# Two-layer graph attention with a merged feed-forward block: in the edge passes TensorE transposes a tile five tiles ahead of the step, not six

**Trace summary.** How to read it: one execution, slowest core, us unless ns; L and a number is a source line. 1 busy time by engine, 2 the same in 40 slices (tenths; PEclk the granted TensorE clock), 3 DMA queues, 4 the chain that set the end, 5 groups by cost and what they waited for, 6 DMA issues and landing times. The chain is left out here.

```text
span 3015.7 us, 40978 instructions
## 1 busy us (share of the span) xinstructions
PE 2626.2 (87%) x11205; PEld 1799.2 (60%) x11205; DVE 2491.3 (83%) x5677; ACT 1690.6 (56%) x4291; POOL 1233.7 (41%) x1138
## 2 busy tenths in 40 slices
PE   6999999788888099999988888861899999979996
PEld 5777777333433078888864333420788888746665
DVE  7989998699999366677757999994988888379997
ACT  3545555277777433333323777783777788525554
POOL 0012220577776133333317877752333333014443
PEclk8999999899999599999999999985899999989999
DMA  8989999588887488887756888865999999469999
GB/s 319 343 306 317 319 320 348 186 241 238 246 236 208 125 271 277 271 267 262 263 199 213 241 244 242 238 188 187 380 359 351 348 350 345 136 184 250 250 251 156
DMA packets 321184, 789.72 MB, mean 262 GB/s; under 512 B 53838, under 2 KB 54384, under 8 KB 310746
## 3 DMA queue, kind: packets, MB, share of 16 engines
q1 hardware_dynamic: 220440, 540.20, 51.3%
q0 software_dynamic: 98064, 243.10, 33.0%
q10 hardware_dynamic: 2452, 3.79, 0.4%
HBM read 469.66 MB, written 329.28 MB: 265 GB/s over the span
## 5 line engine op out<-in xcount | busy, mean ns | idle before, releaser
L890 PE MATMUL bank<-wr,nT_e 128*128 128x512 f32 x1280 | 608.0, 620 | 0.0
L1047 PE MATMUL bank<-whi,t_hi 128*128 128x512 f32 x1256 | 525.0, 418 | 24.1 <-DVE t_lo L406 24.1
L1049 PE MATMUL bank<-whi,t_lo 128*128 128x512 f32 x1256 | 499.3, 398 | 0.0
L1048 PE MATMUL bank<-wlo,t_hi 128*128 128x512 f32 x1256 | 499.0, 397 | 0.0
L890 PEld LDWEIGHTS bank<-wr,nT_e 128*128 128x128 f32 x1280 | 243.4, 201 | 251.0 <-issue 251.0
L914 POOL DMA_INDIRECT vin<-touched,node_slot x157 | 170.9, 1088 | 336.3 <-DMA vin<-rows 327.8
L914 POOL DMA_INDIRECT g_vin<-touched,node_slot x157 | 173.8, 1107 | 326.8 <-DMA g_xin<-in_x 293.1
L706 ACT ACTIVATE done_e<-acc_e,inv_e 128x128 f32<-128x128 f32 x640 | 203.7, 389 | 153.9 <-issue 123.2
L1047 PEld LDWEIGHTS bank<-whi,t_hi 128*128 128x128 f32 x1256 | 237.9, 189 | 74.2 <-issue 17.6
L986 ACT CAST t_hi<-bank 128x512 fp32r<-128x512 f32 (+1 forms) x157 | 91.8, 585 | 329.3 <-PE bank L1049 329.2
L1049 PEld LDWEIGHTS bank<-whi,t_lo 128*128 128x128 f32 x1256 | 238.0, 189 | 58.9
(11 more groups left out here) (245 smaller groups left out, 6183.3 us busy)
## 6 DMA issues: line engine op xcount, KB each, us to landing
rows<-t_row SPq DMA_DIRECT2D x312, 512.0 KB, 4.4
w_e<-w_e POOLq DMA_DIRECT2D x80, 512.0 KB, 4.8
touched<-done_e SPq DMA_DIRECT2D x160, 256.0 KB
xin<-in_x SPq DMA_DIRECT2D x156, 256.0 KB, 4.6
xTin<-in_xT SPq DMA_DIRECT2D x156, 256.0 KB
vin<-rows SPq DMA_DIRECT2D x156, 256.0 KB, 3.9
g_vin<-rows SPq DMA_DIRECT2D x156, 256.0 KB
g_xin<-in_x SPq DMA_DIRECT2D x156, 256.0 KB
```

The source lines that it names most:

```text
L890: pe.matmul(psR[b][:, :], nT[:, b, cc, :], wr[:, cc, :], start=(cc == 0), stop=False)
L1047: pe.matmul(ps, hi[:, cc, :], whi[:, cc, :], start=(cc == 0), stop=False)
L1048: pe.matmul(ps, hi[:, cc, :], wlo[:, cc, :], start=False, stop=False)
L1049: last = pe.matmul(ps, lo[:, cc, :], whi[:, cc, :], start=False, stop=(cc == KC - 1))
```

**Starting point.**

| | before |
|---|---|
| time, median of 3 runs | 3015.6 us (3013.95 to 3020.34) |
| the profiled execution's own time | 3017.46 us |
| span of its profile | 3015.7 us |
| TensorE, VectorE, ScalarE, GpSimd busy | 87%, 83%, 56%, 41% |
| granted TensorE clock, mean over the span | 0.935 |
| `roots` matmuls (L890), both passes | x1280, 608.0 us, mean 620 ns |
| `transposes` matmuls (L882), both passes | x640, 111.4 us, mean 299 ns |

**Reference program.**

```python
def _gatv2(x, src, dst, Wl, bl, Wr, br, att, bias):
    xl = (x @ Wl + bl).reshape(N, H, C)
    xr = (x @ Wr + br).reshape(N, H, C)
    e = leaky_relu(xl[src] + xr[dst], 0.2)
    logits = einsum('ehc,hc->eh', e, att)
    m = segment_max(logits, dst, num_segments=N)
    p = exp(logits - m[dst])
    s = segment_sum(p, dst, num_segments=N)
    alpha = p / s[dst]
    out = segment_sum(xl[src] * alpha[..., None], dst, num_segments=N)
    return out.reshape(N, H * C) + bias
# src, dst: the edges and then one loop per node
n = layernorm(x)
h = elu(_gatv2(n, src, dst, Wl0, ...))
x = x + _gatv2(h, src, dst, Wl1, ...)
x = x + ffn(layernorm(x))
```

**Patch.** In the edge passes' list of TensorE the transposes of a tile stand five tiles ahead of the step instead of six. The list was: transposes of tile k+6, product of tile k+4. It is now: transposes of tile k+5, product of tile k+4. No instruction is added or removed, and the lists of the other engines are the same.

```diff
@@ edge_pass, the TensorE block
                 pe.matmul(psR[b][:, :], bias_ones[:, :], root_bias[:, :], start=False, stop=True).then_inc(s["root"], 1)
 
-            pipeline(T, [(transposes, 6), (roots, 4)])
+            pipeline(T, [(transposes, 5), (roots, 4)])
             pe.wait_ge(s["share_exps"], 2)
```

**Effect.** Run time stayed within half a per cent, down by 0.32%.

The changed kernel takes 3007.23 us (median of 7 runs, 3004.32 to 3009.07), the kernel before 3015.93 us in the runs beside it: a ratio of 0.9968, 95% interval 0.9956 to 0.998, so 0.3% faster. The profiled execution took 3007.57 us with a span of 3005.8 us, 9.9 us less than before.

What follows compares the result with a forecast made beforehand. The prediction took VectorE to set the pace in the steady edge passes, losing time only to late products. From 3015.6 us it took 5 (steady parts) and 3 (starts), about 3007.6; it predicted 3007.5 us, range 2997 to 3018.

Steps and rivals of the forecast that it cites:

- ceilings (12 and 4 us): Edge passes: at most about 12 us from late gathers in both; first product 2.0 us earlier at each pass start.
- VectorE sets the pace, and loses time only where products come late: Steady edge pass: VectorE busy 59.28 of 60 us undisturbed; waits for products 6.4 us from 600 to 960 us.
- a low clock in one such stretch: Pass one, 660 to 720 us: granted clock 0.89, VectorE busy 56.37 us, about 2.9 us less than the next stretch.
- The steady parts give 5 us: Steady edge passes: a late gather holds a product back one step (about 5.4 us) less; 5 us counted on.
- The starts give 3 us: Pass starts: first product no longer behind third tile's transposes; 1 to 2 us per pass, 3 in both.
- TensorE then waits in short, regular gaps, perhaps with fewer spells of lower clock: Steady edge passes: TensorE waits briefly for VectorE's banks; some long gaps go, perhaps low-clock spells too; no separate size.
- The way to slower, a copy too close to its use: Edge passes: ScalarE's copy has about 4 us less, stalling TensorE; costs 12 us, giving 3027 us; slower had chance 0.08.

Runs made afterwards that it cites:

- run 54: Not a run number: 54 counts VectorE products in the run of the kernel before with gathers eight ahead instead of seven; 3057.88 us against 3015.8 us.

**Why the prediction was right.**

Both gains that were forecast came. The larger one by the profile, and the main cause by it, is in the steady part of the edge passes: a late gather held back a product that did not need its rows, and now holds it back one tile's time less, so VectorE's wait for products fell from 6.4 to 0.2 us in 360 us of pass one, and the two steady parts took 6.3 us less. The other is the earlier first product of each pass, 3.9 us in the two. The kernel went from 3015.9 to 3007.2 us, ratio 0.9968 (0.9956 to 0.998); forecast were 3007.5 us. That it came within 0.3 us is luck: the forecast's 5 and 3 us were shares of ceilings (12 and 4 us), chosen and not worked out, and the interval puts the fall at 6 to 13 us.

- *VectorE sets the pace, and loses time only where products come late:* held. Before, VectorE waited for products 6.4 us of the 360 us from 600 to 960 us of the span; after, 0.2 us. Between its first and last sums of both passes it stood 26.9 us before and 16.5 us after (419.0 + 416.9 less 809.0 us busy; 414.8 + 414.8 less 813.1). Six waits of 0.5 to 2.9 us, gone after the change, made up the difference. Before each of them TensorE waited for gathered rows and then ran a product in part at the low clock, in 4.84 to 6.18 us instead of 3.60; by estimate that slowness cost each time as much as VectorE stood, or more. The forecast noted a low clock in one such stretch, but put the loss down to the waits for rows.
- *The steady parts give 5 us:* they gave 6.3 us in the profile: 10.3 us of waits less, of which VectorE gave back 4.0 us by being busier. Its product with the attention vector alone grew by 5.1 us (118.2 to 123.3 us over both passes): most of these 160 products take 0.68 us, but those that begin early in a product of GpSimd take 1.80 to 1.83 us, and there were eight of them before and twelve after. This term was not in the sum.
- *The starts give 3 us:* they gave 3.9 us: the first product follows the first transposes by 3.0 us instead of 5.0 in pass one. The low clock took part of that back there (this product took 5.21 us instead of 4.55), but not in pass two (5.19 us instead of 5.75).
- *TensorE then waits in short, regular gaps, perhaps with fewer spells of lower clock:* this part was wrong, and no term of the sum was worked out from it. The new gaps are as long as the old (31.2 us in 16 waits, the longest 3.1 us, against 43.8 us in 27, the longest 3.2), and TensorE's granted clock from 600 to 960 us is 0.95 in both. What changed is where TensorE stands when it slows down: before, it waited for rows with VectorE about to run dry (a product of 6.18 us after a wait of 2.58 us cost VectorE 2.94 us); now it waits because both banks are full, and a product of 5.36 us after a wait of 2.96 us cost VectorE nothing.
- *The way to slower, a copy too close to its use,* did not occur: TensorE shows no wait of a product for ScalarE's copy.

Two runs separate the gains. With only the first product of a pass moved the kernel took 3010.25 us, with only the steady part changed 3011.47 us, each against 3015.8 us for the kernel before: 5.5 and 4.3 us less. The intervals (2.4 to 7.8, and 1.2 to 6.6 us) do not say which half is larger; the profiles put the starts at 3 to 4 us and the steady parts at 6 to 7 us. That the steady parts give more is thus read from the profiles alone.

A third run separates the room for the gathers from the order in TensorE's list. With the changed order and the gathers one tile later the waits came back: 42.9 us for gathers and 6.0 us of VectorE from 600 to 960 us, with the time at 3010.77 us, as with only the first product moved. So the order in the steady part helps only because it leaves a late gather more room. Why a gather lands late was not tested.

**What to carry to other kernels.**

In an engine's ordered list, work that waits for a DMA also holds back everything behind it: put it no further ahead than the work that consumes it needs, and let the DMA's issue, not its consumer, run ahead. Count the waits of the engine that sets the pace; here a wait of TensorE in front of full banks cost nothing, and one as long in front of late rows did. Before moving the issue of a DMA, look at what else that engine does: here issuing the gathers one tile earlier on GpSimd's list made the kernel 42 us slower, because GpSimd's vector work then fell on VectorE's.

**What the runs showed of the hardware.**

Two products of 128x512 float32 with both inputs in SBUF, one on VectorE and one on GpSimd, do not overlap freely: in the kernel before with its gathers issued one tile earlier (eight ahead of the step), VectorE's took 0.68 us alone and 1.71 us when it began 0.12 us after GpSimd's of 1.28 us. It ended at 715.96, 0.55 us after GpSimd's end (714.13 + 1.28 = 715.41), as if it had stood for most of GpSimd's. In that run 54 of VectorE's 160 products took 1.71 to 1.82 us, and every one of them began in the first 0.13 us of a GpSimd product and ended 0.56 us after it; none of the 100 that began with no GpSimd product running took over 0.69 us. GpSimd's own products did not get longer (1.26 to 1.32 us; in the kernel before 1.26 to 1.34). The Trainium skill (SBUF — State Buffer, SBUF: two separate sides) says that the shared pair of ports is an exclusive lock, and that a VectorE instruction with two SBUF inputs blocks against a GpSimd one that reads SBUF; the trace agrees. This made VectorE's 160 products 50.3 us longer in all than in the kernel before.
